# Criss-cross attention over eight images: sixteen blocks of the next image's projections beside the softmax instead of twelve, twenty inside the attention passes, nine units apart

## The edit

Block 8 is laid ahead of the turn of the sums, 9 and 10 behind it, 11 to 14 after every third chunk of turned probabilities, and 15 behind the last chunk. Blocks 16 to 35 lie in the passes, nine units apart. VectorE scales the columns' probabilities two chunks ahead instead of one. 32 blocks are held in DRAM in place of 30, and come back in 8 pieces of four blocks instead of 10 of three.

```diff
     EXP_FIRST, EXP_LAST = 1, 7
-    NORM_FIRST = 9
-    PASS_FIRST = 12
+    SUMS_FIRST = 8
+    NORM_FIRST = 11
+    PASS_FIRST = 16
     PER_CT = (NB - PASS_FIRST) // CT
     GAP = 2 * NU // PER_CT
-    HELD = NB - PER_CT
+    HELD = NB - PER_CT + 1
-    KQ_PIECES = 10
+    KQ_PIECES = 8
...  TensorE
                 for i in range(EXP_FIRST, EXP_LAST + 1):
                     beside(i)
+                beside(SUMS_FIRST)
...
                 pe.wait_ge(sum_done, (b + 1) * NCH * 2)
                 turn_stats(sum_row, sum_col)
-                beside(EXP_LAST + 1)
+                beside(SUMS_FIRST + 1)
+                beside(SUMS_FIRST + 2)
...
-                    if c % 4 == 3:
-                        beside(NORM_FIRST + c // 4)
+                    if c % 3 == 2:
+                        beside(NORM_FIRST + c // 3)
+                beside(PASS_FIRST - 1)
...  VectorE (ScalarE has the same blocks in the same places)
+                beside(SUMS_FIRST)
                 join_sums(b)
                 scale_cols(0)
-                beside(EXP_LAST + 1)
+                beside(SUMS_FIRST + 1)
+                scale_cols(1)
+                beside(SUMS_FIRST + 2)
                 for c in range(NCH):
-                    if c + 1 < NCH:
-                        scale_cols(c + 1)
+                    if c + 2 < NCH:
+                        scale_cols(c + 2)
                     keep_cols(b, c)
-                    if c % 4 == 3:
-                        beside(NORM_FIRST + c // 4)
+                    if c % 3 == 2:
+                        beside(NORM_FIRST + c // 3)
+                beside(PASS_FIRST - 1)
```

More of the change, by code:

```diff
@@ L587, in _ @@
                         c += 1
-                beside(EXP_LAST + 1)
+                for i in range(SUMS_FIRST, NORM_FIRST):
+                    beside(i)
                 for c in range(NCH):
                     keep_rows(b, c)
-                    if c % 4 == 3:
-                        beside(NORM_FIRST + c // 4)
+                    if c % 3 == 2:
+                        beside(NORM_FIRST + c // 3)
+                beside(PASS_FIRST - 1)
                 for i in range(PASS_FIRST, NB):
```

## The computation

```python
q = jnp.einsum('oc,bchw->bohw', Wq, x) + bq[None, :, None, None]
k = jnp.einsum('oc,bchw->bohw', Wk, x) + bk[None, :, None, None]
v = jnp.einsum('oc,bchw->bohw', Wv, x) + bv[None, :, None, None]
e_h = jnp.einsum('bchw,bcgw->bhwg', q, k)
e_h = jnp.where(eye[None], NEG_INF, e_h)
e_w = jnp.einsum('bchw,bchv->bhwv', q, k)
attn = jax.nn.softmax(jnp.concatenate([e_h, e_w], axis=-1), axis=-1)
out_h = jnp.einsum('bcgw,bhwg->bchw', v, attn[..., :H])
out_w = jnp.einsum('bchv,bhwv->bchw', v, attn[..., H:])
return gamma[0] * (out_h + out_w) + x
```

## Baseline

| | before |
|---|---|
| time, median of 3 runs | 4008.78 us (4003.8 to 4012.79) |
| profiled execution | 4001.24 us, span 3999.0 us |
| granted TensorE clock, mean | 0.989 |
| TensorE busy | 3881.2 us (97%) |
| VectorE busy | 2086.0 us (52%) |
| ScalarE busy | 1077.2 us (27%) |
| GpSimd busy | 776.1 us (19%) |
| moved by DMA | 967.02 MB, mean 242 GB/s |
| share of the chain that ended last | PE 93%, DVE 4%, ACT 1%, DMA 1%, POOL 1%, issue 1% |

### One profiled run, no edit

The page is one execution under the profiler, slowest core; times in us unless marked ns, Lnnn a source line. Parts: engine busy times, 40 slices in busy tenths (PEclk is TensorE's granted clock), DMA queues, the critical chain, the costliest instruction groups (busy, mean ns, idle before and its releaser), DMA issues.

```text
span 3999.0 us, 68547 instructions
## 1 busy us (share of the span) xinstructions
PE 3881.2 (97%) x27564; PEld 3555.9 (89%) x27564; DVE 2086.0 (52%) x3220; ACT 1077.2 (27%) x1731; POOL 776.1 (19%) x588
## 2 busy tenths in 40 slices
PE   7999999999999999999999999999999999999799
PEld 6888999989999899998999889998899989998699
DVE  2247444674446644466444754447544574446644
ACT  2245111441115411153111621126211351114200
POOL 0027000360004400063000720017100270003500
PEclk9999999999999999999999999999999999999899
DMA  6545799758997599965999659996599857997399
GB/s 185 152 120 178 209 306 302 225 182 251 304 296 228 170 263 302 308 222 155 276 311 300 220 147 297 313 278 208 164 308 312 268 178 205 308 302 220 121 306 271
DMA packets 1002373, 967.02 MB, mean 242 GB/s; under 512 B 55760, under 2 KB 820560, under 8 KB 1002064
## 3 DMA queue, kind: packets, MB, share of 16 engines
q1 hardware_dynamic: 913888, 875.09, 74.4%
q10 hardware_dynamic: 88176, 87.57, 7.1%
HBM read 632.92 MB, written 329.52 MB: 241 GB/s over the span
## 4 chain that ended last, share of the span: by engine, by line
PE 93%; DVE 4%; ACT 1%; DMA 1%; POOL 1%; issue 1%; SPq 0%; POOLq 0%; DVEq 0%; ACTq 0%
PE ps L374 40%; PE ps L441 34%; PE ps L382 10%; PE ps L399 3%; PE ps L406 3%; DVE e_col L667 1%; PE ps L449 1%; DVE e_col L675 1%; PE ps L431 1%; DMA ring_a<-values 1%; PE ps L421 1%; POOL e_row L760 0%; POOL e_col L760 0%; ACT ring_a L537 0%; ACT e_row L557 0%
## 5 line engine op out<-in xcount | busy, mean ns | idle before, releaser
L624 DVE COPY v_out<-ps 128x512 f32<-128x512 f32 x288 | 199.0, 691 | 1088.0 <-PE ps L374 926.8
L374 PE MATMUL ps<-w_hi,x_hi 128*128 128x512 f32 x1824 | 736.4, 404 | 15.6 <-DVE x_lo L616 15.6
L374 PE MATMUL ps<-w_hi,x_lo 128*128 128x512 f32 x1824 | 718.3, 394 | 0.0
L374 PE MATMUL ps<-w_lo,x_hi 128*128 128x512 f32 x1824 | 715.3, 392 | 0.0
L518 ACT ACTIVATE v_out<-ps 128x512 f32<-128x512 f32 x288 | 171.5, 595 | 1667.1 <-PE ps L374 1185.3
L687 DVE SCALAR_TENSOR_TENSOR sums<-ps,gamma_bv,sums 128x384 f32<-128x384 f32 x768 | 460.8, 615 | 296.2 <-PE ps L441 293.6
L684 DVE TENSOR_TENSOR sums<-ps,sums 128x384 f32<-128x384 f32 x768 | 419.5, 556 | 283.3 <-PE ps L441 279.1
L739 POOL MEMSET ring_a<- 64x1536 f32 x8 | 11.0, 1372 | 2441.2 <-PE ps L441 2441.0
L441 PE MATMUL ps<-e_row,ring_a 96*128 96x96 f32 x4096 | 478.7, 277 | 4.3 <-DMA ring_a<-values 4.3
L441 PEld LDWEIGHTS ps<-e_row,ring_a 96*128 96x128 f32 x4096 | 472.2, 194 | 5.0 <-DMA ring_a<-values 5.0
L441 PE MATMUL ps<-e_col,ring_a 96*128 96x96 f32 x4096 | 471.1, 274 | 0.0
(11 more groups left out here) (70 smaller groups left out, 5555.7 us busy)
## 6 DMA issues: line engine op xcount, KB each, us to landing
ring_a<-values SPq DMA_DIRECT2D x1024, 192.0 KB, 6.1
values<-v_out SPq DMA_DIRECT2D x576, 256.0 KB, 4.9
sums<-x_dram SPq DMA_DIRECT2D x384, 384.0 KB, 7.5
out_dram<-sums SPq DMA_DIRECT2D x384, 384.0 KB, 5.6
ring_b<-values SPq DMA_DIRECT2D x512, 192.0 KB, 6.2
x_in<-x_dram ACTq DMA_DIRECT2D x167, 512.0 KB, 7.1
x_in<-x_dram SPq DMA_DIRECT2D x61, 512.0 KB, 5.0
ring_a<-x_dram SPq DMA_DIRECT2D x60, 512.0 KB, 5.3
```

The source lines that it names most:

```text
L374: mm = nc.tensor.matmul(ps[:, V_BANK + t, 0:C], v[p][:, k, at], w[:, k, :], start=(i == 0), stop=(i == 3 * KT - 1))
L624: nc.vector.tensor_copy(v_out[1][:, :], ps[:, V_BANK + 1, 0:C]).then_inc(v_kept[1], 1)
```

## Measured

The edit saved 1.5% of the run time.

The changed kernel takes 3949.51 us, median of four runs (3942.07 to 3952.19), against 4008.84 us: a ratio of 0.985, 95% interval 0.9832 to 0.9867, or 59.3 us less. The profiled execution has a span of 3939.8 us instead of 3999.0, 59.2 us less. It is the fastest of the four runs of the kernel after, at a mean granted clock of 0.994, and the other three have 0.990 to 0.991, so what its trace shows of the clock is the best case.

What follows compares the result with a forecast made beforehand. TensorE was taken to bound the kernel with unchanged work, so only idle time and clock could change. Minus 21, 13, 8 and 4 plus 4 gives minus 42 us: 4008.8 becomes 3967 us, range 3948 to 3994.

Steps and rivals of the forecast that it cites:

- The turn of the sums: In seven softmaxes, block 8's matmuls cover TensorE's wait for VectorE's last sum, at most 3.1 us each: minus 21 us.
- The clock: Behind the idle turn, the next block's value matmuls regain full clock, 2.6 us for five images: minus 13 us.
- The chunks: Waits for VectorE's copies of turned probabilities, 26.1 us, ease by a third with groups of three, scaled two ahead: minus 8 us.
- The wait ahead of the energies: Before the energies, 6.2 us of waits shrink as last block and split lie 17 units from the end: minus 4 us.
- Denser passes: In the passes, the same bytes move in four blocks' less time, bringing short waits for value tiles: plus 4 us.
- The strongest way to the other side: In the passes, full DMA engines set the pace, so passes shrink less than the softmax grows: 4047 us; slower 0.09.

## Review

### Why the prediction held, and where it was off

The time was forecast at 3967 us, in a range of 3948 to 3994, and came out at 3949.5, near the lower end. The direction and the two kinds of gain, idle time and clock, were right; one term was too small by more than half, one came out near its size by luck, and the reason given for the clock was wrong in part. Some 5 of the 59 us belong to no term: they lie in the first image's blocks and in the last image, where the profiled runs differ by 10.2 us at half clock.

**Main cause.** TensorE has the same matmuls to do, and with sixteen of the next image's blocks beside the softmax its gaps there are covered or shorter. Over seven images its idle time fell from 55.4 to 17.2 us, and its busy time by 15.8 us, because the seven stretches at half clock (27.3 us together) are gone in the profiled run. The place of one block doesn't do it: with the twelve blocks of before moved one place forward, so that one covers the turn of the sums, 22 us of waits went, but half clock rose from 27.3 to 92.2 us, 7.3 us of new waits came at the last chunk, and the kernel took 4008.6 us, a ratio of 1.0011. Filling that kernel's gaps with matmuls that compute nothing gave 3986.0 us, with no half clock left in the softmaxes. In the profiled runs it is 38.3 us longer than the kernel after, and its unused matmuls take 38 us: sixteen blocks put useful work in their place. Whether groups of three chunks alone, with fewer than sixteen blocks, would do as well wasn't run.

**The turn of the sums, forecast at minus 21 us.** Block 8 was to cover a wait of 3.1 us an image, and it did: over seven images the waits fell from 21.9 us to none. With block 8 alone put back behind the turn they were 22 us again and the kernel took 3985.3 us.

**The clock, forecast at minus 13 us.** The size was near by luck: 27.3 us at half speed lose 13.7, and busy time fell by 15.8. The forecast took the loss of image 2, 2.6 us in a block's value matmuls, for five images. But image 2 has 6.8 us at half clock and the other six have 3.4 us each, and all seven images have a stretch. The count of five rested on a stretch of image 1 from 710 to 855 us with a mean clock of 1.00; the half clock began at 853.8 us, inside it, and the stretch from 853 to 858 us shows 0.66. The price was too high and the count too low, and the two cancel. The step that failed is the cause: the half clock was laid to the idle stretch at the turn alone. Filling most of that stretch with unused matmuls left 34.1 us of half clock, 30.7 of them now behind the first group of chunks, and the time at 4001.9 us, within 0.1% of before. The gain in clock needed both: the turn covered, and the chunks cut shorter or filled.

**The chunks, forecast at minus 8 us.** This is the step that failed in size: the waits fell by 18.7 us, from 26.1 to 7.4. The prediction held that each group still goes at VectorE's pace, and took a third. But in a group of either length TensorE turns the first two chunks without such a wait; only from the third on does it wait for a copy, 0.62 us on average before and 0.34 after, and a group of three has half as many such chunks as one of four, so that an image has 3 of these waits in place of 6. In the changed kernel with columns scaled one chunk ahead the waits were 13.8 us, so the shorter groups, with one block more between them, are worth about 12 us, and the second chunk ahead about 6. The latter alone, in the kernel before, also took 6.2 us off the waits, yet made it slower, 4011.3 us, with 71.7 us of half clock.

**The wait ahead of the energies, forecast at minus 4 us.** It fell by 1.6 us, from 6.2 to 4.6. The last block and its split do lie 17 units from the end now, but VectorE's last sums are waited for even so, up to 0.7 us in each of seven images.

**Denser passes, forecast at plus 4 us.** The new waits in the passes come to 3.4 us over seven images in the profiled run, at a DMA share of 1.10 and 324 GB/s, so the DMA engines carried more than the 310 GB/s of before in the same stretch. Nor were the bytes quite the same: 970.69 MB were moved against 967.02, as the keys and queries of two more blocks go through DRAM. The strongest way to the other side, 4047 us by full DMA engines, didn't come about. It isn't free of risk: with block 8 behind the turn, and with columns scaled one chunk ahead, which leaves the passes as they are in both, half clock followed waits of 0.65 to 2.1 us there. The kernel after may have such stretches too: its profiled run (3942.07 us) has a clock of 0.994, and the other three, 3948.61 us and more, have 0.990 to 0.991, which stands for some 20 to 28 us more at half speed (an estimate, twice the missing share of the span). Where they lie, no trace shows.

Over the seven images the terms as measured are minus 21.9, 18.9 (the copy waits without the last image's), 15.8 and 1.6, plus 3.4: minus 54.8, against 54 in the profiled runs.

### What to carry to other kernels

Count what a gap costs twice: once as idle time, and once as what the engine then does at half clock, and find the latter by the granted clock in stretches that reach some microseconds past the gap. A gap that is closed or filled may only hand the half clock to the next sparse place, so look at all of them before pricing one, and let a longer list of useful work from another stage fill them evenly. When a chain of two engines is cut into groups, count the waits in a group: here the first two items were free, so groups of three waited once and groups of four twice.

### What the runs showed of the hardware

- No gap in the chunks of the kernel with twelve blocks moved forward is longer than 1.5 us, and yet the clock falls to half twice an image. In image 2 TensorE was busy for 3.49 and 3.36 of 5 us in the stretches where the two falls came or just ahead of them; a stretch of 3.62 of 5 us between them brought none. With block 8 behind the turn the clock even fell to half behind a single wait of 0.65 us, and with the turn filled behind one of 0.93 us ahead of one image's energies, while the waits of up to 0.9 us at the same place of five other images brought nothing. The Trainium skill, in "TensorE: Matmul & The Clock Gate", section "A second HAM failure mode: psum-queue depth-cycling", tells of another kernel in which small idle times between groups of matmuls let the clock swing. The trace agrees, with the numbers above.
- Matmuls without use can pay: 154 of them, 38 us of TensorE's time, most of it in gaps, made a kernel 22.5 us faster, with 3.4 us at half clock in place of 92.2 over seven images. In another kernel 84 of them, at the turn of the sums alone, changed nothing (4001.9 us, ratio 0.9995).
- A change that took 6 us off the waits made the kernel 8 us slower, with 44 us more at half clock: columns scaled two chunks ahead in groups of four.
